# Expert tiles of 128 rows become tiles of two 64-row halves, each half with its own expert, in the last stage of an attention-and-mixture kernel

### What does this kernel compute?

```python
x = x + attention(layernorm(x))            # x is (4, 1024, 128), float32
...
logits = x @ w_router.T                    # E = 16 experts
_, top_idx = jax.lax.top_k(logits, 1)
scores = jax.nn.sigmoid(logits) * mask     # mask: one-hot of top_idx
masked_inputs = scores.T[:, :, None] * x[None, :, :]
gate_up = jnp.einsum('eth,ehf->etf', masked_inputs, gate_up_proj)   # (16, 128, 512)
gate, up = jnp.split(gate_up, 2, axis=-1)
expert_out = jnp.einsum('etf,efh->eth', up * silu(gate), down_proj) # (16, 256, 128)
out = shared + expert_out.sum(axis=0)
```

### What was edited?

The mixed rows are sorted into halves of 64 rows; a tile holds two halves, each with its own expert. That makes 20 tiles, 10 pairs. A product becomes two products of 64 stationary columns, writing PSUM partitions 0 to 63 and 64 to 127. The lower half takes its weights by register as before; for the upper half VectorE copies the expert's weights into a fixed buffer ahead of time. In these pairs TensorE's order becomes: h transposes of this pair, x transposes of the pair after next, both products of the next pair, down products of this pair. The stores of the other rows, spread over the pairs, go three to a pair instead of two.

```diff
+SUB = P // 2
...
         self.n = len(rows)
 
-        self.need = (valid - E) // P + E
-        self.tiles = -(-self.need // U) * U
+        self.subs_of = subs_of
+        self.need = (valid - E) // (P // subs_of) + E
+        self.tiles = -(-self.need // (subs_of * U)) * U
+        self.subs = subs_of * self.tiles
         self.groups = [(4 * g, min(4 * g + 4, self.n)) for g in range(-(-self.n // 4))]
...
-MIXED = Tokens("mixed", [j for j in range(ROWS) if j % 3 == 0], B * NOUT)
+MIXED = Tokens("mixed", [j for j in range(ROWS) if j % 3 == 0], B * NOUT, 2)
...
+        def upper_copied(run, k, down):
+
+            if not down:
+                return max(2 * k, 1)
+            return min(2 * k + 3, 2 * run.n)
+
+        def upper_experts(engine, run, k, regs):
+
+            engine.load(regs, fb[run.t.name]["te"][0:1, (k + run.first) * 4 + U:(k + run.first) * 4 + 2 * U])
+            return [engine.snap(r, min_val=0, max_val=E - 1) for r in regs]
+
         block = ctx.enter_context(nc.Block())
...
-                    for b, part in stores[2 * k - 6:2 * k - 4]:
+                    for b, part in stores[3 * k - 9:3 * k - 6]:
...
                 def pair(i, k, ahead):
+                    if run.t is MIXED:
+                        copy_h(run, i, k)
+                        if ahead > 1:
+                            copy_x(run, i, k + 2, k % 2)
+                        if ahead:
+                            for u in range(U):
+                                silu(run, i, k + 1, u, (k + 1) % 2)
+                        return
                     if ahead:
                         silu(run, i, k + 1, 0, (k + 1) % 2)
...
-                tile_bases(q)
+                tile_bases(q, SUB)
...
+            def upper_gate_up(k):
+
+                if k >= 2:
+                    dve.wait_ge(s_eg, (k - 1 + RUNS[2].g0) * U)
+                for u, ex in enumerate(upper_experts(dve, RUNS[2], k, expert)):
+                    ins = V.tensor_copy(w_gu_mixed[:, k % 2, u], gu[:, bass.ds(ex * (2 * F), 2 * F)])
+                ins.then_inc(s_upper, 1)
+
+            def upper_down(k):
+
+                if k >= 2:
+                    dve.wait_ge(s_ey, k - 1 + RUNS[2].g0)
+                for u, ex in enumerate(upper_experts(dve, RUNS[2], k, expert)):
+                    ins = V.tensor_copy(w_dw_mixed[:, k % 2, u], dw[:, bass.ds(ex * F, F)])
+                ins.then_inc(s_upper, 1)
+
...
+            upper_gate_up(0)
+            upper_gate_up(1)
+            upper_down(0)
...
             def pair(i, k, ahead):
+                if ahead > 1:
+                    upper_gate_up(k + 2)
                 if ahead:
                     gate(RUNS[2], i, k + 1, (k + 1) % 2)
+                if ahead:
+                    upper_down(k + 1)
                 add_base(i, k)
                 if k == 1:
...
             def gate_up(run, i, k, b, u):
                 ex = pe.snap(then[u], min_val=0, max_val=E - 1)
                 pe.wait_ge(s_ex, i + (k + run.g0 + 1))
-                T.matmul(b_gu(run, b)[u], e_xT[:, b, u], gu[:, bass.ds(ex * (2 * F), 2 * F)],
+                if run.t is OTHERS:
+                    T.matmul(b_gu(run, b)[u], e_xT[:, b, u], gu[:, bass.ds(ex * (2 * F), 2 * F)],
+                             start=True, stop=True).then_inc(s_eg, 1)
+                    return
+                T.matmul(b_gu(run, b)[u][0:SUB], e_xT[:, b, u, 0:SUB], gu[:, bass.ds(ex * (2 * F), 2 * F)],
+                         start=True, stop=True)
+                if not u:
+                    pe.wait_ge(s_upper, upper_copied(run, i + k, False))
+                T.matmul(b_gu(run, b)[u][SUB:], e_xT[:, b, u, SUB:], w_gu_mixed[:, (i + k) % 2, u],
                          start=True, stop=True).then_inc(s_eg, 1)
 
...
                 pe.wait_ge(s_eo, i + (k + run.g0 + (0 if run is RUNS[2] and (type(i) is not int or i + k) else 1)))
                 pe.wait_ge(s_ehc, i + (k + run.g0 + 1))
+                if run.t is OTHERS:
+                    for u in range(U):
+                        for f in (0, 1):
+                            ins = T.matmul(b_y(run, k % 2)[:, u * D:(u + 1) * D], e_hT[:, u, f * P:(f + 1) * P],
+                                           dw[:, bass.ds(ex[u] * F + f * D, D)], start=(f == 0), stop=(f == 1))
+                    ins.then_inc(s_ey, 1)
+                    return
+                pe.wait_ge(s_upper, upper_copied(run, i + k, True))
                 for u in range(U):
+                    y = b_y(run, k % 2)[:, u * D:(u + 1) * D]
                     for f in (0, 1):
-                        ins = T.matmul(b_y(run, k % 2)[:, u * D:(u + 1) * D], e_hT[:, u, f * P:(f + 1) * P],
-                                       dw[:, bass.ds(ex[u] * F + f * D, D)], start=(f == 0), stop=(f == 1))
+                        T.matmul(y[0:SUB], e_hT[:, u, f * P:f * P + SUB], dw[:, bass.ds(ex[u] * F + f * D, D)],
+                                 start=(f == 0), stop=(f == 1))
+                        ins = T.matmul(y[SUB:], e_hT[:, u, f * P + SUB:(f + 1) * P],
+                                       w_dw_mixed[:, (i + k) % 2, u, f * D:(f + 1) * D], start=(f == 0), stop=(f == 1))
                 ins.then_inc(s_ey, 1)
 
...
                 def pair(i, k, ahead):
+                    if run.t is MIXED:
+                        h_transposes(run, i, k)
+                        if ahead > 1:
+                            pe.wait_ge(s_ex, k + run.g0 + 2)
+                            x_transposes(run, i, k + 2, k % 2, loaded(i, k + 2))
+                        if ahead:
+                            next_experts(run, i, k + 1)
+                            for u in range(U):
+                                gate_up(run, i, k + 1, (k + 1) % 2, u)
+                        down(run, i, k, now if ahead else then)
+                        return
                     if ahead:
```

More of the change, by code:

```diff
@@ L35, with __init__ @@
 U = 2
+SUB = P // 2
 class Tokens:
-    def __init__(self, name, rows, valid):
+    def __init__(self, name, rows, valid, subs_of):
         self.name, self.rows = name, rows
         self.n = len(rows)
-        self.need = (valid - E) // P + E
-        self.tiles = -(-self.need // U) * U
+        self.subs_of = subs_of
+        self.need = (valid - E) // (P // subs_of) + E
+        self.tiles = -(-self.need // (subs_of * U)) * U
+        self.subs = subs_of * self.tiles
         self.groups = [(4 * g, min(4 * g + 4, self.n)) for g in range(-(-self.n // 4))]
@@ L54, in __init__ @@
         self.t, self.first, self.n, self.g0, self.base = t, first, n, g0, base
-OTHERS = Tokens("others", [j for j in range(ROWS) if j % 3], 2 * B * (N // 3))
-MIXED = Tokens("mixed", [j for j in range(ROWS) if j % 3 == 0], B * NOUT)
+OTHERS = Tokens("others", [j for j in range(ROWS) if j % 3], 2 * B * (N // 3), 1)
+MIXED = Tokens("mixed", [j for j in range(ROWS) if j % 3 == 0], B * NOUT, 2)
 def row_valid():
@@ L95, in constants @@
     parts["prefer"] = np.tile(E - np.arange(E)[None, :], (P, 1))
-    parts["tile_rows"] = np.tile(P * np.arange(OTHERS.tiles)[None, :], (P, 1))
+    parts["sub_rows"] = np.tile(SUB * np.arange(MIXED.subs)[None, :], (P, 1))
     parts["tile_row"] = P * p[:, None]
@@ L382, in build @@
             if t is MIXED:
-                q["r_te"], q["r_tf"] = take(t.tiles * E), take(t.tiles)
+                q["r_te"], q["r_tf"] = take(t.subs * E), take(t.subs)
             else:
@@ L434, in build @@
                                                            ].rearrange("p (b u d) -> p b u d", b=DEEP, u=U)
+        at = L1 * 5 * P + DEEP * U * (2 * D + 1)
+        w_gu_mixed = steps[:].rearrange("p a b c -> p (a b c)")[:, at:at + 2 * U * 2 * F
+                                                                ].rearrange("p (b u f) -> p b u f", b=2, u=U)
+        at += 2 * U * 2 * F
+        w_dw_mixed = steps[:].rearrange("p a b c -> p (a b c)")[:, at:at + 2 * U * F
+                                                                ].rearrange("p (b u f) -> p b u f", b=2, u=U)
+        assert at + 2 * U * F <= NT * 5 * P
         e_to = sb("e_to", [P, MIXED.tiles // U, U], I32)
@@ L485, in build @@
         s_to, s_sent = sem("s_e_tokens"), two("s_e_sent")
+        s_upper = sem("s_upper_weights")
         s_rv, s_rg = sem("s_route_vector"), sem("s_route_gpsimd")
@@ L756, in _ @@
             stores = [(b, part) for b in range(B) for part in range(5)]
+            assert 3 * (run.n - 3) >= len(stores)
             for k in range(DEEP):
@@ L1455, in centre_router, with tile_bases @@
                 V.tensor_scalar(wnat[0:E, 6], wnat[0:E, 6], wr_stats[0:E, 6:7], None, ALU.subtract).then_inc(s_wc, 1)
-            def tile_bases(q):
+            def tile_bases(q, rows):
                 en = lambda ap: ap.rearrange("p (e n) -> p e n", e=E)
-                link(V.tensor_scalar(q["r_ni"], q["r_sum"], float(P - 1), None, ALU.add))
-                link(V.tensor_scalar(q["r_ni"], q["r_ni"], 7, 7, ALU.logical_shift_right, ALU.logical_shift_left))
```

(16 more changed lines are left out.)

### What did one profiled run look like?

One profiled execution on the slowest core, in us unless ns is written; L12 is line 12 of the kernel. 1 busy time (PEld: TensorE's weight loads), 2 busy tenths in 40 slices (PEclk: granted clock), 3 DMA queues, 4 the chain that ended last, 5 costly groups with the idle time before them and its releaser, 6 DMA issues.

```text
span 578.3 us, 7106 instructions
## 1 busy us (share of the span) xinstructions
PE 513.8 (89%) x1883; PEld 272.4 (47%) x1883; DVE 465.3 (80%) x782; ACT 275.4 (48%) x579; POOL 391.1 (68%) x401
## 2 busy tenths in 40 slices
PE   3799999999999999889888898989999999789992
PEld 2544434445554534344355555544554346446552
DVE  4889999998999999999788898589999888524331
ACT  3657655455554645333254266554554435614341
POOL 3288788978787878875697433347767767576554
PEclk9999999999999999999899999999999999999997
DMA  6910125930000378000261123311100001143440
GB/s 173 213 48 18 37 66 143 302 97 1 1 0 1 96 237 284 0 1 1 61 168 38 47 57 93 97 36 29 36 28 10 10 1 47 64 151 104 109 115 0
DMA packets 42411, 43.65 MB, mean 75 GB/s; under 512 B 4776, under 2 KB 35622, under 8 KB 41992
## 3 DMA queue, kind: packets, MB, share of 16 engines
q1 hardware_dynamic: 38212, 36.66, 23.6%
q0 software_dynamic: 3120, 6.09, 3.7%
q10 hardware_dynamic: 1040, 0.43, 0.3%
HBM read 24.79 MB, written 19.37 MB: 76 GB/s over the span
## 4 chain that ended last, share of the span: by engine, by line
PE 60%; DVE 18%; issue 8%; POOL 6%; ACT 5%; DMA 2%; POOLq 0%; SPq 0%; DVEq 0%; ACTq 0%
PE ps L2247 9%; DVE grown L1696 6%; PE ps L2196 6%; PE ps L2264 5%; PE ps L2206 5%; PE ps L2197 5%; POOL grown L1293 4%; DVE ps L1730 3%; PE ps L2305 3%; PE ps L1952 3%; PE ps L2308 3%; PE ps L2306 3%; PE ps L2178 2%; PE ps L2254 2%; PE ps L2164 2%
## 5 line engine op out<-in xcount | busy, mean ns | idle before, releaser
L1696 DVE TENSOR_TENSOR grown<-ps,steps 128x1536 f32<-128x1536 f32 x64 | 112.2, 1752 | 1.7
L1293 POOL TENSOR_TENSOR grown<-grown 128x512 f32<-128x512 f32 x64 | 80.6, 1268 | 41.7 <-DVE grown L1718 41.1
L2196 PE MATMUL ps<-grown,cst 128*128 128x512 f32 x128 | 69.4, 624 | 11.9 <-DVE grown L1696 11.5
L2247 PE MATMUL ps<-steps 128*128 x128 | 65.8, 610 | 5.6 <-issue 4.9
L1038 ACT ACTIVATE uv<-ps 128x512 f32<-128x512 f32 x64 | 38.1, 597 | 65.5 <-DVE grown L1718 64.1
L1172 POOL TENSOR_TENSOR uv<-uv,steps 128x512 f32<-128x512 f32 x64 | 67.5, 1075 | 0.0
L2197 PE MATMUL ps<-grown,cst 128*128 128x512 f32 x128 | 66.1, 598 | 0.0
L2206 PE MATMUL ps<-uv,cst 128*128 128x512 f32 x128 | 60.4, 594 | 0.1
L1381 POOL TENSOR_TENSOR early<-state,qT 128x512 f32<-128x512 f32 x22 | 37.7, 1712 | 32.2 <-DVE state L1710 32.2
L1582 DVE TENSOR_TENSOR e_h<-rk,ps 128x256 f32<-128x256 f32 x64 | 25.3, 418 | 36.9 <-PE ps L2254 20.1
L1718 DVE TENSOR_TENSOR grown<-ps,steps 128x512 f32<-128x512 f32 x64 | 43.5, 680 | 5.6 <-PE ps L2196 5.0
(11 more groups left out here) (258 smaller groups left out, 1045.8 us busy)
## 6 DMA issues: line engine op xcount, KB each, us to landing
steps<-gate_up_proj SPq DMA_DIRECT2D x1, 4096.0 KB, 15.6
slot_rows<-no_row SPq DMA_DIRECT2D x1, 3469.5 KB, 15.8
steps<-slot_rows SPq DMA_DIRECT2D x13, 257.0 KB, 3.0
xs_others<-zeros SPq DMA_DIRECT2D x1, 2496.0 KB, 10.9
steps<-xs_others SPq DMA_DIRECT2D x19, 128.0 KB, 2.2
ys_others<-e_y SPq DMA_DIRECT2D x19, 128.0 KB, 1.8
early<-chain_m SPq DMA_DIRECT2D x4, 512.0 KB, 6.3
xf<-x SPq DMA_DIRECT2D x4, 495.0 KB
```

What stands on the lines that cost most here:

```text
L1293: G.tensor_tensor(decayed[:, h], decayed[:, h], work[:, h, 1], ALU.add).then_inc(s_add[h], 1)
L1696: V.tensor_tensor(grown[:, :, h].rearrange("p e (x w) -> p e x w", w=HD), st, per_col(tile, FF, 3, h, HD), ALU.mult).then_inc(s_prod[h], 1)
L2196: T.matmul(bank[2 * h + 1], c["block"], work[:, h, 1], start=True, stop=True).then_inc(s_usum[h], 1)
L2247: T.matmul(b_gu(run, b)[u], e_xT[:, b, u], gu[:, bass.ds(ex * (2 * F), 2 * F)], start=True, stop=True).then_inc(s_eg, 1)
```

### What were the times without the change?

| | |
|---|---|
| time, median of 3 runs (range) | 582.58 us (581.49 to 583.02) |
| span of the profiled execution | 578.3 us |
| busy share: TensorE, VectorE, ScalarE, GpSimd | 89%, 80%, 48%, 68% |
| chain that ended last: TensorE, VectorE | 60%, 18% |
| 540 to 550 us: TensorE busy, VectorE busy | 9.04 us, 2.96 us |
| granted TensorE clock in that stretch | 1.00 |
| TensorE busy from 570 us on | 0.00 us |
| VectorE, one addition of 128x1024 in SBUF in the last stage | 1217 ns |

### What was predicted before the run?

TensorE was taken to set the last stretch's pace: 2.15 us gate-and-up, 1.5 down, 0.62 transposes and 0.4 gap make about 4.7 us a pair, ten 47 against 51.4, so 4 us less: 578.6 us, range 571 to 589.

### What happened to the run time?

Change in run time: -1.4%.

The changed kernel took 574.54 us (median; 572.95 to 574.81) against 582.67 us: 8.1 us less, ratio 0.9862 (95% interval 0.9843 to 0.9881). The forecast was 4 us less.

What follows compares the result with a forecast made beforehand.

Steps and rivals of the forecast that it cites:

- ten pairs of thirteen: Last stretch, TensorE: fewer pairs of tiles at 3.95 us each would save 11.9 us, before the cost of halves.
- what two halves cost together: Gate-and-up and down products of a pair cut into 64-column halves: partly overlapping, 2.15 us and 1.5 us.
- five slots of 0.43 us: Gate-and-up products of a pair: only one half's second pass overlaps the other's first, so 2.15 us.
- the 32-column matmuls: Stage before the last stretch: 64 matmuls, about 54 us end to end, start within 24.5 us, so halves run together.
- 1.5 us for the down products: Down products of a pair: sixteen weight loads where eight took 0.97 us, between 1.0 and 1.95 us.
- The transposes and the gap ahead of the products: Per pair on TensorE: 0.62 us for transposes and 0.4 us for the register gap.
- the sum of ten equal pairs: Last stretch: ten pairs of about 4.7 us each, 47 us against 51.4 us before.
- The rival priced at about 598 us: Halves run one after the other: pair 6.7 us, ten pairs 67; no chance of its own, slower got 0.28.
- nothing counted for the copies: VectorE's four added copies per pair, estimated 1 to 2 us, done a pair ahead: counted as no cost.

### Why was the prediction right in direction and half the size?

The prediction was 578.6 us, 4 us less, in a range of 571 to 589; 574.5 us were measured, 8.1 us less.

**Main cause, foreseen.** Tiles of two 64-row halves make ten pairs of thirteen, and a pair costs nearly what it did: 4.11 us on average against 3.90 us. The stretch of the pairs shrank from 50.6 to 42.3 us, and that is the gain. It hangs on the halves running at the same time in different columns of TensorE: with both halves in the same columns the kernel took 594.7 us and a pair 6.13 us.

**The step that was mis-sized: what two halves cost together.** The prediction said that of the two passes of a float32 product only the second pass of one half can overlap the first of the other, so gate-and-up would take five slots of 0.43 us, 2.15 us, instead of four. The trace shows both passes of both halves side by side, starts 0.01 us apart: 1.76 us. The trace of the kernel before had it already: of the 32-column matmuls that the prediction cited for the overlap, the first four all start at 454.0 us and the next four at 454.9 us, so whole products run side by side there. (Their starts span 24.8 us, not the 24.5 that it gives.) It also took 1.5 us for the down products, between 1.0 for the two halves' weight loads together and 1.95 for sixteen in a row; they took 0.98 us, the two halves' loads starting 0.01 us apart too. These two terms, 0.9 us a pair and 9 us in ten, are more than the 4 us by which the forecast fell short. The transposes and the gap ahead of the products, priced at 1.0 us, took 1.4 us on average, and the stretch's start and end together took 0.9 us more than the sum of ten equal pairs allows: 42.3 us in all, where the sum gives 46.7. The Trainium skill, page "TensorEngine Tiling (Array Packing)", section Key Properties, says that different tiles can execute weight loads and matmuls in parallel, and its table Theoretical Speedup gives up to 2x for two of them; the trace agrees: 3.49 us one after the other, 1.76 us side by side, 1.98x.

**The rival priced at about 598 us** was that the halves run one after the other. Forced to, by writing both to the same columns, they cost 2.0 us a pair and 20 us in all: 594.7 us. Its price was right within 4 us, but it isn't what happens.

**Wrong: nothing counted for the copies.** They were taken as hidden because VectorE was busy under a third of the stretch. Without them (the upper halves then all use the first expert's weights in place) the kernel took 571.2 us, 3.3 us less, the idle time ahead of the gate-and-up products fell from 4.5 to 3.1 us, and the stretch of the pairs from 42.3 to 40.7 us. An engine with time to spare is no proof that its new work costs nothing. How the copies delay TensorE stays open; other places or engines for them weren't tried, nor was the old order without them.

**Not priced: the new order.** The prediction summed the parts of a pair as if order were free. It costs time, at the start. With the halves kept and the old order put back the kernel took 571.5 us, ratio 0.9824 (0.9802 to 0.9845) against 0.9862 (0.9843 to 0.9881), intervals that barely touch, and the stretch of the pairs took 40.9 us against 42.3. From the first pair's first product to the third pair's it was 5.61 us against 7.95: in the new order TensorE is idle for 1.3 us there, waiting for the first pair's gating with nothing to run and then for the next products' issue. Some 0.9 us come back behind the last pair's first product. In between a pair takes the same, 4.15 us in the old order and 4.14 in the new: the new order has a gap of 0.27 to 0.79 us ahead of every pair's products, the old one has extra changes between halves and whole tiles, at about 0.1 us each. The next experts are read into TensorE's registers just where the gap is; that this read is the gap was not shown. Whole tiles in the new order were slower by 0.23% (0.09% to 0.37%), with pairs of 3.93 us and a start of 8.87 us against 5.54.

**Not foreseen: the clock.** In the profiled execution of the changed kernel TensorE's granted clock fell to 0.50 for some 3 us ahead of the pairs, behind 2.8 us of idle that the kernel before had too without a fall. The products there took 3.58 us instead of 2.05, so it cost 1.5 us of the gain. With five extra matmuls in the idle time the clock stayed at 1.00 and the kernel took 572.8 us; by the intervals that difference in time isn't certain. The trace of the halves in the old order has no low clock there, so some of the difference between the two orders' times can be the clock; the lengths of the stretch are free of it. Why the clock fell stays open.

So the 11.7 us of three pairs at 3.90 us became 8.3 in the stretch of the pairs: 2.4 us went at its start, which is long only in the new order, 1.7 us into middle pairs of 4.14 us, which are 3.91 us without the copies, and 0.7 us came back at its end. With 1.0 us lost ahead of the stretch and 0.1 behind it the spans differ by 7.2 us. The medians differ by 8.1 us, as both traced executions are the fastest of their kernel: a span of 578.3 us against 578.4 to 581.3 in thirteen others of the kernel before, 571.1 against 572.5 to 573.0 in three others of the changed one. Copies and order were each taken away only by itself, and the new spread of the stores, three to a pair, not at all.

### What carries over to other kernels?

Where padding to whole tiles of 128 rows is large, two tiles of 64 stationary columns with their own moving operands ran side by side on TensorE at the price of one, as they wrote different halves of the PSUM partitions (1.76 us against 3.49 in the same half); count the tiles saved at their old price, then look for what feeds the second half. A reordering that comes along with such a change should be timed by itself: here it took back some of the gain, at the start of the stretch and not in its pairs. Short idle stretches of TensorE ahead of a dense run are worth a look at the granted clock before and after.

### What did the runs show of the hardware?

- Two float32 products of 64 stationary columns each, 512 moving, in different column halves: starts 0.01 us apart in both passes, four products in 1.76 us; in the same columns 3.49 us.
- Going from halves to whole tiles or back cost about 0.1 us (0.58 us from the h transposes to a half's product, 0.49 to a whole transpose).
- The same idle of 2.8 us on TensorE was followed by products of 2.05 us in two traces (clock 1.00) and of 3.42 to 3.65 us in four (in the changed kernel the clock was 0.50 for some 3 us).
